# Attention kernel on one core: wake-up products of another size, tasks between score groups, pairs and output banks in the last two images

### What does this kernel compute?

```python
# layer 0: full attention over 1024 tokens, 8 heads of 16 channels
x_norm = (x - mu) * rsqrt(var + 1e-6) * ln_scale + ln_bias
q, k, v = split(x_norm.reshape(b, n, c) @ w_qkv + b_qkv, 3)
attn = softmax(einsum('bqhd,bkhd->bhqk', q, k) * scale)
x = x + (einsum('bhqk,bkhd->bqhd', attn, v) @ w_out + b_out)
# layer 1: tokens attend to 16 of 64 pooled positions
tokens = x @ Win + b_in
t = layernorm(tokens)
q, k, v = heads(t @ Wq), heads(t @ Wk), heads(t @ Wv)
pk, pv = pool2d(k), pool2d(v)                      # 4x4 means: 64 positions
red = einsum('bhsd,bhpd->bhsp', q, pk).max(axis=(1, 2))
_, top_idx = top_k(red, 16)
attn = softmax(q . pk[top_idx] * scaling)
tokens = tokens + attn . pv[top_idx]
t2 = layernorm(tokens)
tokens = tokens + gelu(t2 @ Wf1 + bf1) @ Wf2 + bf2
out = tokens @ Wout + bout
```

### What does the change do?

`WAKE` is 9 products of 512 columns in place of 24 of 128. In image 0, except at every eighth step, TensorE runs the tasks of a step between its two score groups and no longer behind them. In the last image the weighted sums of steps up to 14 are made in pairs. Image 6's output goes to the banks A and O and no longer takes turns of BC0 and BC1; VectorE takes image 7's tasks up to its first normal form ahead of image 6's output. `WARM` has other counts and a new entry at `rt`, and TensorE waits for the read of S (`last_read`) behind the last image's scores.

```diff
--- before.py
+++ after.py
@@ -55,7 +55,7 @@
 AT_XN, AT_XN_SECOND = (6, 10), (8, 10)
 AT_Q, AT_K, AT_V, AT_TOKX = (17, 19), (21, 23), (25, 29), (32, 37)
 AT_BOUND, AT_FLAG = 28, 30
-LIGHT = 13
+LIGHT, FULL = 13, 14
 After = namedtuple("After", "tok norm1 t q1 pk sc rt rb sel s2 exp2 e2 pt tok2 norm2 tt2 t2 ff gelu wout out")
 USUAL = After(tok=3, norm1=8, t=12, q1=13, pk=15, sc=(18, 19, 20, 21), rt=22, rb=23, sel=25, s2=27, exp2=28, e2=28, pt=30,
               tok2=31, norm2=34, tt2=33, t2=37, ff=(39, 39), gelu=39, wout=40, out=(41, 43))
@@ -65,12 +65,12 @@
 LAST = IMAGES - 1
 
 
-def tail():
+def tail(held=0):
 
     last = [(IMAGES - 1, s) for s in range(AFTER_END)]
     before = [(IMAGES - 2, s) for s in range(STEPS, AFTER_END)]
     k, m = ENDING.wout - STEPS, ENDING.tok + 1
-    return before[:k] + last[:m] + before[k:] + last[m:]
+    return before[:k] + last[:m + held] + before[k:] + last[m + held:]
 
 
 def plan(n):
@@ -82,18 +82,23 @@
 
 def sums_behind(n, s):
 
-    if n in (0, IMAGES - 1) or (n == 1 and s < LIGHT):
+    if n == 0 or (n == 1 and s < LIGHT) or (n == LAST and s > FULL):
         return (s - 1,) if s > 0 else ()
     return (s - 2, s - 1) if s % 2 == 0 and s > 0 else ()
 
 
+def tasks_between(n, s):
+
+    return n == 0 and s % TILES > 0
+
+
 def xn_steps(n):
 
     return AT_XN_SECOND if n == 1 else AT_XN
 
 
-WARM = {ENDING.tok: 4, ENDING.t: 8, ENDING.pk: 2, ENDING.sc[0]: 8, ENDING.sel: 4, ENDING.pt: 12, ENDING.t2: 10}
-WAKE = 24
+WARM = {ENDING.tok: 4, ENDING.t: 4, ENDING.pk: 2, ENDING.sc[0]: 5, ENDING.rt: 8, ENDING.sel: 6, ENDING.pt: 10, ENDING.t2: 10}
+WAKE = 9
 
 K_TOK, K_T, K_Q1, K_PK, K_PV, K_SC, K_RT, K_RB, K_SELK, K_SELV = 0, 2, 4, 6, 7, 8, 16, 17, 18, 19
 K_S2, K_PT, K_TOK2, K_TT2, K_T2, K_FF, K_OUT = 20, 22, 24, 26, 28, 30, 34
@@ -120,10 +125,11 @@
         return ((at.tok, K_TOK, 2), (at.t, K_T, 2), (at.q1, K_Q1, 2), (at.pk, K_PK, 2), (at.sc[0], K_SC, 2), (at.rt, K_RT, 1),
                 (at.rb, K_RB, 1), (at.sel, K_SELK, 2), (at.s2, K_S2, 2), (at.pt, K_PT, 2), (at.tok2, K_TOK2, 2),
                 (at.tt2, K_TT2, 2), (at.t2, K_T2, 2))
-    return ((at.tok, K_TOK, 2), (at.t, K_T, 2), (at.q1, K_Q1, 2), (at.pk, K_PK, 2),
+    uses = ((at.tok, K_TOK, 2), (at.t, K_T, 2), (at.q1, K_Q1, 2), (at.pk, K_PK, 2),
             *((at.sc[j], K_SC + 2 * j, 2) for j in range(PAIRS)), (at.rt, K_RT, 1), (at.rb, K_RB, 1), (at.sel, K_SELK, 2),
             (at.s2, K_S2, 2), (at.pt, K_PT, 2), (at.tok2, K_TOK2, 2), (at.tt2, K_TT2, 2), (at.t2, K_T2, 2),
             *((at.ff[f], K_FF + 2 * f, 2) for f in range(2)), (at.wout, K_OUT, 2))
+    return uses[:-1] if n == LAST - 1 else uses
 
 
 def b_turns():
@@ -259,6 +265,7 @@
         pooled_ready, hot_ready = sem("pooled_ready"), sem("hot_ready")
         out_done = sem("out_done")
         last_filled, last_ff, last_out = sem("last_filled"), sem("last_ff"), sem("last_out")
+        last_read = sem("last_read")
 
         sp_passed, pool_passed, pe_passed, dve_passed = sem("sp_passed"), sem("pool_passed"), sem("pe_passed"), sem("dve_passed")
 
@@ -368,8 +375,8 @@
             def store(n):
 
                 for h in range(2):
-                    if n == LAST:
-                        sp.wait_ge(last_out, h + 1)
+                    if n >= LAST - 1:
+                        sp.wait_ge(last_out, 2 * (n - LAST + 1) + h + 1)
                     else:
                         sp.wait_ge(b_drained[h], b_after(n, K_OUT + h))
                     sp.dma_start(out_v[n][:, 4 * h:4 * h + 4, :], tiles4(Y, h)).then_inc(out_done, 16)
@@ -765,14 +772,17 @@
                         pe.matmul(bank[:, :], wf1_s[:, f * C:(f + 1) * C], half(tT, h), start=True, stop=True)\
                             .then_inc(filled, 1)
                 if s == at.wout and n < LAST:
-                    for h in range(2):
-                        bank, filled = b_turn(n, K_OUT + h)
+                    if n == LAST - 1:
+                        pe.wait_ge(a_drained, len(a_turn_of))
+                        pe.wait_ge(o_turned, PAIRS * IMAGES)
+                    for h in range(2):
+                        bank = OUT_BANKS[h] if n == LAST - 1 else b_turn(n, K_OUT + h)[0]
                         for t in range(4):
                             c = (4 * h + t) * P
                             pe.matmul(bank[:, t * P:(t + 1) * P], tok2T[:, c:c + P], wout_s[:, :], start=(t == 0), stop=False)
                 if s in at.out:
                     h = at.out.index(s)
-                    bank, filled = (OUT_BANKS[h], last_filled) if n == LAST else (BC[h], b_filled[h])
+                    bank, filled = (OUT_BANKS[h], last_filled) if n >= LAST - 1 else (BC[h], b_filled[h])
                     for f in range(2):
                         pe.wait_ge(gelu_ready, 2 * n + 1 + f + (2 * h if n == LAST else 0))
                         for t in range(4):
@@ -785,8 +795,7 @@
 
                 b_ready(LAST, K_PK)
                 pe.wait_ge(q1l_ready, LAST + 1)
-                pe.wait_ge(a_drained, len(a_turn_of))
-                pe.wait_ge(o_turned, PAIRS * IMAGES)
+                pe.wait_ge(last_out, 2)
                 for i in range(2):
                     b_turn(LAST, K_SC + i)
                 for h in range(2):
@@ -799,6 +808,7 @@
                                 mm.then_inc(b_filled[j] if j < 2 else last_filled, 1)
                     if h == 0:
                         mm.then_inc(last_filled, 1)
+                pe.wait_ge(last_read, 1)
 
             def by_token_first(bank, lhs, w, h):
                 by_token(bank, first_filled, [(lhs, w)], h)
@@ -807,7 +817,8 @@
             pe.sem_inc(max_filled, 1)
             pe.wait_ge(consts, 2)
             for _ in range(WAKE):
-                pe.matmul(FIRST[4][:, 0:P], ident[:, :], ident[:, :], start=True, stop=True)
+                pe.matmul(FIRST[4].rearrange("p (a b) -> p a b", a=4), ident[:, :], ident[:, :].unsqueeze(1).to_broadcast([P, 4, P]),
+                          start=True, stop=True)
 
             for h in range(2):
                 pe.wait_ge(xn_ready if h else half_xn, 1)
@@ -858,11 +869,7 @@
                 with pe.Else():
                     pe.sem_inc(max_filled, MAX_TILES)
                     pe.sem_inc(max_turned, 1)
-                for s in range(STEPS):
-                    scores(n, s, 0)
-                    scores(n, s, 1)
-                    for behind in sums_behind(n, s):
-                        weighted(n, behind)
+                def tasks(s):
                     if n > 0:
                         before_tasks(n, STEPS + s)
                     if n + 1 < IMAGES:
@@ -871,6 +878,16 @@
                         after_tasks(n - 2, STEPS + s)
                     if n > 0:
                         after_tasks(n - 1, s)
+
+                for s in range(STEPS):
+                    scores(n, s, 0)
+                    if tasks_between(n, s):
+                        tasks(s)
+                    scores(n, s, 1)
+                    for behind in sums_behind(n, s):
+                        weighted(n, behind)
+                    if not tasks_between(n, s):
+                        tasks(s)
                 for behind in sums_behind(n, STEPS):
                     weighted(n, behind)
 
@@ -1214,15 +1231,15 @@
                     bank, drained = drain_b(n, K_PV)
                     dve.tensor_copy(pkv[:, :], bank[0:POS, 0:2 * C]).then_inc(drained, 1)
                 if n == LAST and s == at.sc[0]:
-                    dve.wait_ge(last_filled, 1)
-                    dve.tensor_reduce(r8[:, 0:1], S[:, :, :].rearrange("p c q -> p (c q)"), AX.X, ALU.max)
+                    dve.wait_ge(last_filled, 3)
+                    dve.tensor_reduce(r8[:, 0:1], S[:, :, :].rearrange("p c q -> p (c q)"), AX.X, ALU.max).then_inc(last_read, 1)
                     for i in range(2):
                         bank, drained = drain_b(n, K_SC + i)
                         ins = dve.tensor_reduce(r8[:, 1 + i:2 + i], bank[:, :], AX.X, ALU.max)
                         if i == 0:
                             ins.then_inc(drained, 1)
                     for i in range(2):
-                        dve.wait_ge(last_filled, 2 + i)
+                        dve.wait_ge(last_filled, 4 + i)
                         ins = dve.tensor_reduce(r8[:, 3 + i:4 + i], OUT_BANKS[i][:, :], AX.X, ALU.max)
                     step(own, ins)
                     dve.tensor_reduce(r1[:, :], r8[:, 0:5], AX.X, ALU.max).then_inc(b_drained[1], 1)
@@ -1303,8 +1320,8 @@
                             .then_inc(drained, 1)
                 if s in at.out:
                     h = at.out.index(s)
-                    if n == LAST:
-                        dve.wait_ge(last_filled, 4 + h)
+                    if n >= LAST - 1:
+                        dve.wait_ge(last_filled, (1 if n < LAST else 6) + h)
                         bank, drained = OUT_BANKS[h], last_out
                     else:
                         bank, drained = drain_b(n, K_OUT + h)
```

(2 more changed lines are left out.)

### Where does the old version spend its time?

One profiled execution on the slowest core, in us unless ns is written; L12 is line 12 of the kernel. 1 busy time (PEld: TensorE's weight loads), 2 busy tenths in 40 slices (PEclk: granted clock), 3 DMA queues, 4 the chain that ended last, 5 costly groups with the idle time before them and its releaser, 6 DMA issues.

```text
span 809.6 us, 14186 instructions
## 1 busy us (share of the span) xinstructions
PE 762.6 (94%) x5001; PEld 364.6 (45%) x5001; DVE 503.5 (62%) x1512; ACT 605.2 (75%) x686; POOL 162.2 (20%) x198
## 2 busy tenths in 40 slices
PE   7889988999999999999999999999999998999967
PEld 5522333345443545345543555345453544334655
DVE  5512545678657775678657775677736783466764
ACT  3597779787887788787987788878887867876313
POOL 2530503410331221410321212410310201100000
PEclk8999999999999999999999999999999999999979
DMA  2543243532433342522523333422414332400100
GB/s 64 105 81 82 51 67 72 105 51 43 94 69 75 55 69 51 121 51 44 101 54 82 64 57 63 111 49 48 77 36 103 66 53 41 109 9 2 32 1 27
DMA packets 44732, 51.32 MB, mean 63 GB/s; under 512 B 15728, under 2 KB 33776, under 8 KB 44656
## 3 DMA queue, kind: packets, MB, share of 16 engines
q1 hardware_dynamic: 44656, 50.35, 32.2%
HBM read 5.45 MB, written 4.19 MB: 12 GB/s over the span
## 4 chain that ended last, share of the span: by engine, by line
PE 61%; ACT 15%; issue 6%; DVE 5%; ACTq 0%; DVEq 0%
PE O L651 21%; PE S L636 15%; ACT Pr L904 10%; PE BC L665 6%; PE BC L657 3%; PE BC L706 2%; PE BC L765 2%; PE BC L684 2%; PE A L665 2%; PE BC L780 2%; PE A L589 2%; ACT hT L953 1%; ACT L904 1%; ACT L953 1%; ACT E L938 1%
## 5 line engine op out<-in xcount | busy, mean ns | idle before, releaser
L904 ACT ACTIVATE Pr<-S 128x1024 f32<-128x1024 f32 x512 | 491.5, 1029 | 116.0 <-PE S L636 112.3
L651 PE MATMUL O<-Pr,Va 128*32 128x512 f32 x2048 | 255.0, 602 | 1.6 <-DVE OT L1130 0.9
L636 PE MATMUL S<-Qs,Ks 49*128 49x512 f32 x1024 | 216.0, 468 | 23.9 <-ACT Pr L904 21.8
L636 PEld LDWEIGHTS S<-Qs,Ks 49*128 49x128 f32 x1024 | 87.1, 184 | 170.8 <-ACT Pr L904 135.5
L651 PEld LDWEIGHTS O<-Pr,Va 128*32 128x32 f32 x2048 | 49.6, 109 | 103.5 <-issue 95.8
L1130 DVE STREAM_TRANSPOSE OT<-O 128x512 f32<-128x512 f32 x32 | 22.8, 714 | 55.4 <-PE O L651 55.2
L1235 DVE TENSOR_REDUCE r<-BC 128x1 f32<-128x512 f32 x56 | 35.9, 683 | 17.3 <-PE BC L706 17.3
L478 POOL TENSOR_SCALAR xn<-X,ln 128x128 f32<-128x128 f32 x56 | 45.8, 829 | 3.3 <-DVE ln L1043 3.3
L517 POOL TENSOR_TENSOR q1l<-q1T,q1h 128x1024 fp32r<-128x1024 f32 x7 | 16.7, 2381 | 142.1 <-DVE q1h L1187 142.1
L509 POOL TENSOR_TENSOR squares<-qh 128x1024 bf16<-128x1024 f32 x7 | 13.3, 1893 | 153.0 <-DVE hot L1257 112.8
L531 POOL TENSOR_TENSOR tokx<-tokx_new,tok_bias 128x1024 f32<-128x1024 f32 x8 | 18.9, 2366 | 120.0 <-DVE tokx_new L1049 120.0
(11 more groups left out here) (232 smaller groups left out, 986.9 us busy)
## 6 DMA issues: line engine op xcount, KB each, us to landing
Qs<-qh SPq DMA_DIRECT2D x128, 64.0 KB, 2.3
Ks<-kh SPq DMA_DIRECT2D x128, 64.0 KB, 2.3
Q1s<-q1h SPq DMA_DIRECT2D x56, 128.0 KB, 2.4
X<-in_x_dram SPq DMA_DIRECT2D x8, 512.0 KB, 4.1
Qs<-ql SPq DMA_DIRECT2D x64, 64.0 KB, 2.3
Ks<-kl SPq DMA_DIRECT2D x64, 64.0 KB, 2.3
attnT<-On SPq DMA_DIRECT2D x128, 32.0 KB, 2.0
out_dram<-Y SPq DMA_DIRECT2D x16, 256.0 KB, 2.8
```

What stands on the lines that cost most here:

```text
L636: mm = pe.matmul(S[:, c, a * HALF:(a + 1) * HALF], Ks[head, j, kb * P:(kb + 1) * P], Qs[head, j, c * HALF:(c + 1) * HALF], start=True, sto ...
L651: mm = pe.matmul(O[r:r + 32, :], Va[:, kb, 2 * j + a, :], Pr[:, (STEPS * n + s) % 3, c, a * HALF:(a + 1) * HALF], start=(kb == 0), stop=(k ...
L904: act.activation(Pr[:, g % 3, c, :], S[:, c, :], ACT.Exp, scale=SCALE).then_inc(probs_ready, 1)
```

### What were the times without the change?

| | |
|---|---|
| median of 3 runs | 808.82 us (807.91 to 809.05) |
| profiled execution, its own time | 811.36 us |
| profiled execution, span | 809.6 us |
| TensorE (PE) busy | 762.6 us, 94% |
| ScalarE (ACT) busy | 605.2 us, 75% |
| VectorE (DVE) busy | 503.5 us, 62% |
| GpSimd (POOL) busy | 162.2 us, 20% |
| mean granted TensorE clock | 0.985 |

### Did it help?

New time over old: 0.992, so faster.

| | before | changed |
|---|---|---|
| median | 809.26 us (807.91 to 810.85, 6 runs) | 803.46 us (801.07 to 804.79, 6 runs) |
| ratio | | 0.992 (0.9898 to 0.9942) |
| span of the profiled execution | 809.6 us | 800.8 us |
| mean granted clock of it | 0.985 | 0.993 |

The kernel is faster, by 5.8 us in the medians. The two profiled executions lie 8.8 us apart: the one of the kernel before took 811.36 us, more than any of its six timed executions, and the one of the changed kernel 802.54 us, the second shortest of its six. A difference of single traces therefore has to be checked stage by stage.

A forecast was written before the change was run, and what follows sets the result against it. TensorE, busy 97% of the time from 150 to 700 us, was taken to carry an earlier first image through to the end; 3.0 + 1.0 + 0.2 + 1.0 + 2.3 = 7.5 us, from 808.8 to 801.3, range 798.5 to 804.5.

The forecast's parts named there:

- The start: Before the first scores: nine 512-column wake-up products remove TensorE's 2.49 us idle, q and k products end earlier; 3.0 us.
- The tasks of the first image: Image 0: tasks placed where TensorE waits for exponentials before a score group fill its idle time; 1.0 us.
- The pairs: Last image: weighted sums made in pairs save 0.2 us.
- Order and banks at the end: Tail: image 6's output additions behind the normal form, and fewer wake-up passes before the last scores; together 1.0 us.
- Full clock at the selection: Selection products in the tail: eight wake-ups after the first maximum leave shorter gaps, so full clock; 2.3 us.

### Why was the prediction right on the time and wrong in four of its terms?

The forecast was 801.3 us (798.5 to 804.5), and 803.46 was measured, 5.8 us faster than before where 7.5 were forecast. That the time lies in the range is luck: four of the five terms of the sum were wrong, and their errors, of both signs, nearly cancel.

**The main cause of the gain** is TensorE's order of work in the first and the last image, and only for the smaller part the clock, in which the forecast put most of its sum (3.0 us at the start, 2.3 at the selection). With only the tasks of image 0 moved between the two score groups, the kernel before became 3.9 us faster (2.4 to 5.3). With only the changes to the last two images (pairs, banks, VectorE's order, wake-ups of the tail) it became 4.8 us faster (3.1 to 6.5). With only the larger wake-up products it gained 0.4 us, which is not distinguishable from nothing (1.9 faster to 1.1 slower).

The clock has a share in these gains. The low-clock time of an execution is twice its span times what its mean granted clock lacks to 1. It was 18.5 us in the mean of 28 executions of the kernel before, 16.2 with the tasks moved, 11.4 with the changes to the last two images, and 13.1 in the changed kernel. Between executions of one kernel, over all kernels run here, each us more of it goes with 0.33 us more time. By this estimate 0.8 us of the tasks' 3.9 and 2.3 us of the 4.8 in the last two images are less time at low clock, and 3.1 and 2.5 us are the order. For the whole change 1.3 to 1.8 of the 5.8 us would be the clock (from 17.1 us of low-clock time in the 18 executions of the kernel before on another chip, or from the 18.5).

**The start, 3.0 us forecast: the wrong step.** The forecast was that larger wake-up products close an idle time of 2.49 us and keep the q and k products at full clock, so that the first scores come 3 us earlier. In time they gave 0.4 us. The two profiled executions do differ by 3.08 us up to the first exponential. The step that failed was to take the low clock of one execution for a property of the kernel. The profiled execution of the kernel before had two half-clock stretches ahead of its first scores, 12.1 to 18.9 and 25.7 to 29.1 us. With the same 24 small wake-up products three other kernels were profiled, and their first stretch was 6.8, 6.8 and 3.4 us long, with none behind it before the scores. Their first exponentials came at 30.55, 29.87 and 29.49, against 31.56. Six kernels with the nine large products had it at 27.93, 28.31, 28.41, 28.48, 29.59 and 29.71. The means differ by 1.6 us, not 3.0. In two of the six (29.59 and 29.71) a half-clock stretch at 24 to 27 us slowed other products; in three a stretch of 3.4 or 6.8 us began at 30 to 32 us, inside the first image. The forecast also took a group of transposes of 1.96 us ahead of the first scores for one at half clock: the low stretch ended at 29.1 us, where they began, and in the changed kernel they take 1.95 us at full clock. Where the low stretch falls changes from one execution to the next. The Trainium skill (TensorE: Matmul & The Clock Gate, on the HAM clock gate) says that the activity window runs freely, so that the same kernel turns at different points depending on its phase at the start. These profiles agree: behind the same 24 products the clock fell at 11.3, 11.6, 12.1 and 13.2 us, and stayed at half for 3.4 or 6.8 us. Chance is perhaps not all of it. In five of six profiles with the tasks between the score groups a low stretch began at 30 to 32 us, inside the first image, and in none of the four with the tasks behind them; no run shows why.

**The tasks of the first image, 1.0 us forecast: right mechanism, too small.** I counted 3.6 us of TensorE's idle time between 45 and 80 us and took a quarter of it. Five of the ten tasks stand behind that window. With tasks behind both groups two steps with one projection of the next image took 5.01 us and had 0.36 us of idle time before the second group; with the task between the groups they took 4.54 us and had none. From 71 to 91 us TensorE was idle for 2.08 us in the one case and 0.37 in the other. The first image then takes 72.2 us (a profile without a low stretch) in place of 75.0, so 2.8 us. With a low stretch of 3.4 us at its beginning it took 73.6 and with one of 6.8 us 74.8, so the clock can take back 1.4 or 2.6 us. That is why the single trace showed only 1.53.

**The pairs, 0.2 us forecast: too small.** Three profiles with single sums and no low stretch in the last image had 91.56, 91.61 and 91.61 us for it. Six with pairs had 88.66 to 90.12, mean 89.4. That is 2.2 us. A weighted pair takes 1.92 us where two single ones take 1.06 each, and it stands where TensorE otherwise waits 0.88 us for an exponential. With single sums put back alone the median was 803.73 us, so the medians by themselves don't show the difference; the stretch does. Those five executions happened to have less low-clock time, 9.0 us in the mean against 13.1 in the changed kernel, which by the estimate above hides 1.4 us.

**Order and banks at the end, 1.0 us forecast: right.** The forecast was 1.2 us from making the normal form ahead of image 6's output, 0.9 given back by VectorE, and 0.7 from a shorter wake-up. From the second `tok` addition to the normal form 5.51 us in place of 6.49. Of this VectorE gives 0.6 back, since the pooling starts 3.25 us behind the first piece of the normal form in place of 2.66, and the shorter wake-up (10 passes in place of 16) returns about as much: to the first maximum it takes 9.45 in place of 9.51.

**Full clock at the selection, 2.3 us forecast: did not come.** The forecast was that eight wake-ups inside an idle time of 4.38 us leave only shorter gaps, and that the products behind them then run at full clock. The stretch from the first maximum over S to the second row maximum was 13.54 us before and 13.30 after. In other profiles with the new wake-ups it was 13.95, 13.95, 13.98 and 12.93, so no gain on average. In the profile of the changed kernel the low stretch began at 769.4 us, and the products that matter stood inside it. The step that failed was that shorter gaps keep the clock up. With the gaps ahead of the transpose filled by products of 49 rows TensorE was busy for all of 765 to 770 us and the granted clock was 0.50 (1.2 GHz), for 13.7 us in all; the queued wake-ups then held up the transpose, and the stretch took 17.00 us. With the same time filled by fp32 products of 128 rows the clock stayed at full speed through the selection, the products of the selected keys took 2.02 us in place of 3.75, and the stretch 11.91 us. That is 1.6 us less than before and 1.4 less than in the changed kernel, so a part of the 2.3 us is to be had, with wake-ups of another kind. This kernel measured 800.92 us, 0.9889 of the kernel before (0.9856 to 0.9922); in time this is not separated from the changed kernel's 0.992 (0.9898 to 0.9942), while its low-clock time, 0 to 6.4 us against 9.6 to 14.5, is. The two kinds differ in rows (49 and 128) and also in type (fp32r in one pass, fp32 in two recorded ones), and no run here parts the two.

**Left open.** The three parts alone add up to 9.1 us, and together they give 6.5 by the ratio (4.7 to 8.3). With intervals of 1.5 to 1.9 us on each part this may be chance. The low-clock time could account for it too: by the estimate above less of it gives 0.8, 2.3 and 1.5 us to the three parts (14.1 us with the wake-up products alone), 4.6 together, and only 1.3 to 1.8 to the changed kernel. No run settles it.

### What carries over to other kernels?

Before a low-clock stretch of a trace goes into a sum, ask whether every execution has it: compare the mean clocks of the timed executions, or take a second profile. Where ScalarE and TensorE alternate, put side work into TensorE's wait between two groups and not behind both, and look at the period of steps that have such work. Judge wake-up products by the granted clock behind them and not by the busy share: here ones of 49 rows (fp32r) kept TensorE busy at 0.50, and fp32 ones of 128 rows held 1.00.

### What did the runs show of the hardware?

- TensorE with no idle time from 765 to 770 us, most of it on products of 49 rows from one set of rows, was granted 0.50, where fp32 products of 128 rows in the same place were granted 1.00. Rows and type differ between the two, and no run parts them.
- Executions of one kernel differ by 6.9 us (the kernel before on the second chip, 806.09 to 812.96 in 28 runs), and their low-clock time runs from 9.7 to 29.2 us along with it.
- Products of 49 rows and 512 columns that all use one set of rows started 227 ns apart at full clock and 427 ns apart at half clock; sixteen that alternate between two sets of rows took 2.11 us at full clock, about 132 ns each.
